# Graph attention over gathered edges: another order of the first loads and of the table of h, and another last group of edges

**Trace summary.** One profiled execution on the slowest core, in us unless ns is written; L12 is line 12 of the kernel. 1 busy time (PEld: TensorE's weight loads), 2 busy tenths in 40 slices (PEclk: granted clock), 3 DMA queues, 4 the chain that ended last, 5 costly groups with the idle time before them and its releaser, 6 DMA issues.

```text
span 175.3 us, 2554 instructions; the slowest of 8 cores (168.8 to 175.3 us)
## 1 busy us (share of the span) xinstructions
PE 136.9 (78%) x681; PEld 86.2 (49%) x681; DVE 111.1 (63%) x332; ACT 58.7 (33%) x104; POOL 51.5 (29%) x59
## 2 busy tenths in 40 slices
PE   0000199999895998778799988899999999999840
PEld 0000199974442334253478252655454644999830
DVE  0398936598288979998780797976546253121880
ACT  0036952654161542663610027303132222403100
POOL 0000760376076134710280375507260000000000
PEclk9999999999997899999995699999999999996995
DMA  4998999831015931100010085204110000000010
GB/s 109 239 314 259 361 349 257 273 116 51 9 32 124 381 122 46 36 23 4 2 47 15 2 262 203 60 0 43 19 50 14 0 2 2 4 0 4 17 35 12
DMA packets 4484, 17.08 MB, mean 97 GB/s; under 512 B 1024, under 2 KB 1952, under 8 KB 3824
## 3 DMA queue, kind: packets, MB, share of 16 engines
q1 hardware_dynamic: 2880, 12.19, 22.4%
q0 software_dynamic: 1584, 4.66, 10.0%
HBM read 14.67 MB, written 2.18 MB: 96 GB/s over the span
## 4 chain that ended last, share of the span: by engine, by line
PE 54%; DVE 13%; DMA 13%; issue 7%; DVEq 4%; POOL 2%; SPq 2%; ACT 1%; ACTq 0%
PE ps_x L650 16%; DMA weights<-weights_in 10%; PE ps_sum L691 5%; PE ps_x L731 4%; DVE top_idx L977 4%; PE ps_sum L849 4%; PE ps_scoreT L656 3%; DMA h_edge<-h_table,edge_col 3%; PE ps_misc L720 3%; PE ps_scoreT L662 3%; PE ps_scoreT L824 2%; DVE relu_z L1028 2%; PE ps_hT L640 2%; DVE cand_val L956 2%; POOL h_edge L435 2%
## 5 line engine op out<-in xcount | busy, mean ns | idle before, releaser
L435 POOL DMA_INDIRECT h_edge<-h_table,edge_col x44 | 43.1, 980 | 53.7 <-DVEq L1008 25.2
L650 PE MATMUL ps_x<-hT,weights 128*128 128x512 f32 x88 | 46.8, 648 | 4.5 <-issue 2.0
L1028 DVE TENSOR_TENSOR relu_z<-ps_x,neg_x1T 128x512 f32<-128x512 f32 x44 | 29.4, 686 | 22.6 <-PE ps_x L650 21.2
L650 PEld LDWEIGHTS ps_x<-hT,weights 128*128 128x128 f32 x88 | 16.1, 203 | 18.3 <-issue 18.3
L824 PE MATMUL ps_scoreT<-weights 128*128 128x1 f32 x16 | 3.5, 352 | 21.1 <-DMA weights<-weights_in 21.1
L496 ACT ACTIVATE scoreT<-ps_scoreT 128x512 f32<-128x512 f32 x11 | 6.6, 598 | 38.6 <-PE ps_scoreT L662 38.2
L977 DVE FIND_INDEX8 top_idx<-best,adj 128x8 uint32<-128x3328 f32 (+1 forms) x6 | 17.1, 2849 | 0.0
L956 DVE MAX8 cand_val<-adj 128x8 f32<-128x416 f32 (+2 forms) x35 | 14.1, 474 | 0.9 <-issue 0.9
L824 PEld LDWEIGHTS ps_scoreT<-weights 128*128 128x128 f32 x16 | 3.5, 330 | 21.1 <-issue 21.1
L691 PE MATMUL ps_sum<-prob_ring,h_edge 128*128 128x64 f32 (+1 forms) x88 | 11.5, 274 | 1.0 <-DVE prob_ring L1051 0.8
L691 PEld LDWEIGHTS ps_sum<-prob_ring,h_edge 128*128 128x128 f32 x88 | 10.7, 191 | 3.0 <-issue 3.0
(11 more groups left out here) (173 smaller groups left out, 186.7 us busy)
## 6 DMA issues: line engine op xcount, KB each, us to landing
adj<-adj_in SPq DMA_DIRECT2D x3, 1664.0 KB, 13.7
h_table<-h_all SPq DMA_DIRECT2D x2, 576.0 KB, 5.7
weights<-weights_in SPq DMA_DIRECT2D x1, 1026.0 KB, 16.8
x_all<-x_in SPq DMA_DIRECT2D x1, 832.0 KB, 6.3
const<-const_in SPq DMA_DIRECT2D x1, 710.0 KB, 12.1
h_edge<-h_table,edge_col POOLq DMA_INDIRECT x44
x_all<-x_in SPq DMA_DIRECT2D x1, 576.0 KB, 8.4
last_weights<-last_in SPq DMA_DIRECT2D x1, 576.0 KB, 8.4
```

Of the source, the lines that this page charges most:

```text
L435: pool.indirect_dma_start(h_edge[b][:, c, :], None, h_table, bass.IndirectOffsetOnAxis(ap=edge_col[b][:, c:c + 1], axis=0)).then_inc(s_gat ...
L650: T.matmul(ps_x2[s % XR][:], w2[:, h * D:(h + 1) * D], hT[g % 2][:], start=True, stop=True).then_inc(s_x2, 1)
L1028: V.tensor_tensor(relu_z[s % ZB][:].rearrange("p (u s) -> p u s", s=slot), ps_x2[s % XR][:].rearrange("p (u s) -> p u s", s=slot), units[: ...
```

**Starting point.**

| what | value |
|---|---|
| time, median of 3 runs | 177.86 us (176.96 to 178.91) |
| profiled execution | 176.83 us |
| its slowest core's span | 175.3 us (cores 168.8 to 175.3) |
| PE busy | 136.9 us, 78% |
| DVE busy | 111.1 us, 63% |
| ACT busy | 58.7 us, 33% |
| POOL busy | 51.5 us, 29% |
| the chain that ended last | PE 54%, DVE 13%, DMA 13%, issue 7%, DVEq 4% |

**Task.**

```python
def _gatv2_head(x, A_shape, w1, w2, a, Wlin):
    x1 = x @ w1
    x2 = x @ w2
    E = leaky_relu(x1[:, None, :] + x2[None, :, :], negative_slope=0.01)
    s = E @ a
    s = tanh(s / 8.0) * 8.0
    s = exp(s) * A_shape
    s = s / sum(s, axis=-1, keepdims=True)
    out = s @ x @ Wlin.T
    return leaky_relu(out, negative_slope=0.01)

# N = 3327 nodes, D = 128, 4 heads; adj is sparse, a few rows are dense
h = maximum(layernorm(x), 0.0)
heads = [_gatv2_head(h, adj, w1[k], w2[k], a[k], Wlin[k]) for k in range(4)]
out = x + concatenate(heads, axis=-1) @ w
```

**Change tried.** The first loads come in another order: x of the table in three pieces, the heavy tile's adjacency, the small part of the constants, x of the core's own rows, the weights. The table of h is written in three pieces (ScalarE normalises 21 of its 26 blocks, GpSimd 5) and the own rows are normalised and written last; the gathers wait for the table's three pieces alone. The second tile's adjacency is loaded behind the table, the third's once the first group is gathered, together with the rest of the constants. TensorE's dummy products fall from 6 to 2 and stand before the own rows' transposes, and the product that spreads lin1 over the edges moves into group 0. The second tile's second round (block 3) moves from the sixth to the last group, so the third data tile (T_B) is summed in one batch and the last sums to arrive are those of T_MID, which are multiplied by Wlin in a separate, accumulating product. VectorE's searches move accordingly.

```diff
@@ -69,19 +69,21 @@
...
-GROUPS = [(0, 0), (0, 1), (1, 0), (2, 0), (2, 1), (3, 0), (4, 0), (4, 1), (5, 0), (6, 0), (5, 1)]
+GROUPS = [(0, 0), (0, 1), (1, 0), (2, 0), (2, 1), (4, 0), (4, 1), (5, 0), (5, 1), (6, 0), (3, 0)]
...
-BATCHES = [(0, 1), (2,), (3, 4), (5,), (6, 7), (8,), (9,), (10,)]
+BATCHES = [(0, 1), (2,), (3, 4), (5, 6), (7, 8), (9,), (10,)]
...
-KEEP_BUSY = 6
-RUNS = [(T_HEAVY, (0, 1), 0, CH), (T_MID, (2, 3), 0, CH), (T_A, (4,), 0, CH), (T_B, (5,), 0, GC), (OV, (6,), 0, OV_CH),
-        (T_B, (7,), GC, CH)]
-RUN_B0, RUN_OV, RUN_LAST = 3, 4, 5
-SEQ = (T_MID, T_A, T_B, T_HEAVY)
-DEN = {T_HEAVY: 0, T_MID: 1, T_A: 2, OV: 3, T_B: 4}
+KEEP_BUSY = 2
+RUNS = [(T_HEAVY, (0, 1), 0, CH), (T_MID, (2,), 0, CH), (T_A, (3,), 0, CH), (T_B, (4,), 0, CH), (OV, (5,), 0, OV_CH),
+        (T_MID, (6,), 0, GC)]
+RUN_B, RUN_OV, RUN_LAST = 3, 4, 5
+SEQ = (T_A, T_B, T_MID, T_HEAVY)
+DEN = {T_HEAVY: 0, T_MID: 1, T_A: 2, T_B: 3, OV: 4}
+DEN_LAST = 5
+SPREADS = (0, 1, 2, 4, 5, 6, 3)
 PARTS = 8 // OV_SLOT
...
@@ -90,10 +92,11 @@
...
-C_IOTA = C_SLOTU + UPC
+C_REC = C_SLOTU + UPC
+C_LATER = C_REC + 4 * N_FIELDS
+C_IOTA = C_LATER
 C_TRI = C_IOTA + ROWS
-C_REC = C_TRI + P
-C_ONES = C_REC + 4 * N_FIELDS
+C_ONES = C_TRI + P
...
@@ -342,11 +346,13 @@
...
-        MISC = ["perm0", "perm1", "perm2", "perm3", "perm4", "ov_pos", "ov_rec", "perm5", "ov_hT", "perm6", "ov_x1",
-                "ov_lin1", "ov_edge_lin1", "bad", "den_first", "den_ov", "den_rows", "den_b1", "den_last"]
-        PIECES = ((17, XT), (0, 9), (9, 17))
-        PERM_AT = {1: 3, 3: 4, 5: 5, 6: 6}
-        EDGES_AT = {0: 2, 2: 3, 4: 4, 6: 5, 7: 6}
+        MISC = ["perm0", "perm1", "perm2", "perm4", "perm5", "ov_pos", "ov_rec", "ov_hT", "perm6", "ov_x1", "ov_lin1", "perm3",
+                "ov_edge_lin1", "bad", "den_first", "den_ov", "den_rows", "den_m1", "den_last"]
+        PIECES = ((0, 9), (9, 17), (17, XB), (XB, XT))
+        ACT_PART = ((0, 9), (9, 12), (17, XB), (XB, XT))
+        POOL_PART = (12, 17)
+        PERM_AT = {2: 4, 3: 5, 6: 6, 7: 3}
+        EDGES_AT = {0: 2, 3: 4, 4: 5, 7: 6, 8: 3}
         STEPS = NG * H
 
         def misc_no(use):
@@ -392,27 +398,38 @@
...
-            for z in range(len(PIECES)):
-                load_x(z)
...
+            def load_const(lo, hi, s):
+                sp.dma_start(const[:, lo:hi], const_in[:, lo:hi]).then_inc(s, 16)
+
+            def write_table(z):
+                lo, hi = PIECES[z]
+                sp.dma_start(h_table[0:NP, :].rearrange("(p b) d -> p b d", b=XB)[:, lo:hi, :],
+                             h_all[:, lo:hi, :]).then_inc(s_table, 16)
+
+            load_x(0)
+            load_x(1)
+            load_x(2)
             load_adj(T_HEAVY)
-            sp.dma_start(const[:], const_in).then_inc(s_const, 16)
+            load_const(0, C_LATER, s_const)
+            load_x(3)
             sp.dma_start(weights[:], weights_in).then_inc(s_w, 16)
+            sp.wait_ge(s_norm, 1)
+            write_table(0)
+            sp.wait_ge(s_norm, 2)
+            sp.wait_ge(s_norm_pool, 1)
+            write_table(1)
+            sp.wait_ge(s_norm, 3)
+            write_table(2)
             load_adj(T_MID)
-
-            for z, (lo, hi) in enumerate(PIECES):
-                if z < 2:
-                    sp.wait_ge(s_norm, z + 1)
-                else:
-                    sp.wait_ge(s_norm_last, 1)
-                sp.dma_start(h_table[0:NP, :].rearrange("(p b) d -> p b d", b=XB)[:, lo:min(hi, XB), :],
-                             h_all[:, lo:min(hi, XB), :]).then_inc(s_table, 16)
-                if hi == XT:
-                    sp.dma_start(h_table[NP:TABLE, :].rearrange("(t p) d -> p t d", p=P),
-                                 h_all[:, XB:XT, :]).then_inc(s_table, 16)
+            sp.wait_ge(s_norm, 4)
+            sp.dma_start(h_table[NP:TABLE, :].rearrange("(t p) d -> p t d", p=P),
+                         h_all[:, XB:XT, :]).then_inc(s_table_units, 16)
+            sp.wait_ge(s_gather[0][0], GC * 16)
             load_adj(T_A)
+            load_const(C_LATER, C_END, s_const_later)
 
             sp.wait_ge(s_gather[1][0], GC * 16)
             load_adj(T_B)
@@ -427,27 +444,28 @@
             def gather(g):
 
                 b, half = GROUPS[g]
-                pool.wait_ge(s_idx, b + 1)
+                pool.wait_ge(s_idx, SPREADS.index(b) + 1)
...
+                        h_edge[b][:, c, :], None, h_table[0:NP, :],
...
-            lo, hi = PIECES[2]
-            pool.wait_ge(s_rstd, 3)
+            lo, hi = POOL_PART
+            pool.wait_ge(s_rstd, 2)
...
-            nc.gpsimd.tensor_scalar(h_all[:, lo:hi, :], h_all[:, lo:hi, :], 0.0, None, ALU.max).then_inc(s_norm_last, 1)
-            pool.wait_ge(s_table, 4 * 16)
+            nc.gpsimd.tensor_scalar(h_all[:, lo:hi, :], h_all[:, lo:hi, :], 0.0, None, ALU.max).then_inc(s_norm_pool, 1)
+            pool.wait_ge(s_table, 3 * 16)
...
             pool.wait_ge(s_ovrec, 1)
+            pool.wait_ge(s_table_units, 16)
...
                 sums = ps_sum[:].rearrange("p (c h u) -> p h c u", c=n_chunks, h=H)[:, :, lo:hi, :]
-                if t in (T_MID, T_A, T_B):
+                if r == RUN_LAST:
+                    to = last_sum[:]
...
                              ACT.Copy, scale=SLOPE).then_inc(s_slope, 1)
 
             act.wait_ge(s_eps, 1)
+            S.activation(sqrt_dump[:], eps_c[:], ACT.Sqrt)
             deviations(0)
+            act.wait_ge(s_rstd, 1)
+            lo, hi = ACT_PART[0]
+            normalise(lo, hi - 4)
             deviations(1)
-            act.wait_ge(s_rstd, 1)
-
-            normalise(XB, XT)
+            normalise(hi - 4, hi).then_inc(s_norm, 1)
+            act.wait_ge(s_rstd, 2)
+            normalise(*ACT_PART[1]).then_inc(s_norm, 1)
             deviations(2)
-            normalise(PIECES[0][0], XB).then_inc(s_norm, 1)
-            act.wait_ge(s_rstd, 2)
-            normalise(*PIECES[1]).then_inc(s_norm, 1)
+            act.wait_ge(s_rstd, 3)
+            normalise(*ACT_PART[2]).then_inc(s_norm, 1)
+            deviations(3)
+            act.wait_ge(s_rstd, 4)
+            normalise(*ACT_PART[3]).then_inc(s_norm, 1)
             act.wait_ge(s_units_ps, 1)
             S.activation(hT_unit[:, 0:4, :].rearrange("p t u -> p (t u)"), ps_hT[:], ACT.Copy).then_inc(s_units, 1)
             for t in range(4):
                 act.wait_ge(s_x1_ps, t + 1)
                 S.activation(neg_x1T[t][:].rearrange("p h u -> p (h u)"), ps_x2[t % 2][:], ACT.Copy,
                              scale=-1.0).then_inc(s_x1, 1)
-                if t == 1:
-                    count(T_HEAVY, (0, 1))
+            copy_hT(0)
             act.wait_ge(s_el1_ps, 1)
             S.activation(edge_lin1[:, 0:4].rearrange("p t c h -> p (t c h)"), ps_score[:, 0:4 * CH * H],
                          ACT.Copy).then_inc(s_el1, 1)
-            count(T_MID, (0,))
-            copy_hT(0)
             for g in range(NG):
 
                 k = batch_ending(g - 3)
@@ -571,21 +594,25 @@
                 if r is not None:
                     copy_run(r)
                 if g == 1:
+                    count(T_MID, (0,))
+                if g == 2:
                     count(T_MID, (1,))
-                if g == 2:
+                if g == 3:
                     count(T_A, (0,))
-                if g == 3:
+                if g == 4:
...
                 if g == 6:
                     count(T_B, (1,))
                 if g:
                     copy_scoreT(g - 1)
                 if g == 10:
-                    copy_run(RUN_B0)
...
 
                 pe.wait_ge(s_den, 1)
-                for t in (T_MID, T_A, T_HEAVY):
...
@@ -801,13 +829,19 @@
...
-                if t in (T_MID, T_HEAVY):
+                if t in (T_B, T_HEAVY):
 
                     pe.wait_ge(s_relu, STEPS)
                 for h in range(H):
                     T.matmul(ps_lin[t][:, h * OUT_N[t]:(h + 1) * OUT_N[t]], wlinT[:, h * D:(h + 1) * D],
                              row_sum[:, h, OUT_AT[t]:OUT_AT[t] + OUT_N[t]], start=(h == 0), stop=False,
                              skip_group_check=True)
+
+            def last_times_wlin():
+                pe.wait_ge(s_evac, RUN_LAST + 1)
+                for h in range(H):
+                    T.matmul(ps_lin[T_MID][:, h * P:h * P + HU], wlinT[:, h * D:(h + 1) * D], last_sum[:, h, :], start=False,
+                             stop=False, skip_group_check=True)
 
...
-            pe.wait_ge(s_norm, 1)
+            perm(0)
+            for _ in range(KEEP_BUSY):
+                T.matmul(ps_sum[:], ident, w1, start=True, stop=True)
+            pe.wait_ge(s_norm, 4)
             for t in range(4):
                 last = T.transpose(ps_hT[:, t * P:(t + 1) * P], h_all[:, XB + t, :], ident)
             last.then_inc(s_units_ps, 1)
-            perm(0)
...
             x1(ps_x2[1], 1, s_x1_ps)
...
-            pe.wait_ge(s_l1, 4)
-            for t in range(4):
-                last = edge_lin1_of(t, ps_score[:, t * CH * H:(t + 1) * CH * H])
```

(118 more changed lines are left out.)

42 lines of the change are left out of this document (23 added, 19 removed).

**Forecast.** TensorE's chain was taken to bound the first stage, VectorE the first groups, TensorE later, both alternating last. 6 us earlier, less 2, 1 and nearly 1, about 3 gained with some slack recovered: 174.4 us, between 170.8 and 178.2.

**Effect.** Run time went up by 6.7%.

The changed kernel takes 189.11 us (median of 10 runs, 187.37 to 191.63) against 178.31 us (median of 10 runs) of the kernel before beside it: 1.067 times the time, 95% interval 1.058 to 1.075. In the profiled execution the slowest core's span went from 175.3 to 187.7 us, and all eight spans (177.8 to 187.7 us) are longer than the longest of before.

The account below looks back on a forecast made before the run.

Parts of the forecast that it names:

- The first stage starts the loop 6 us earlier: First stage: earlier weights and no dummies put TensorE's first loop product at about 40 us, 6 us earlier.
- 2 us go to VectorE: First four groups: the second tile's remaining maxima and a search swap make VectorE carry about 2 us more.
- 1 us to the late adjacency: First groups: the fourth tile's adjacency, loaded after the third group's gathers, may come 1 or 2 us late; 1 counted.
- Slack is won back in the middle: Behind group 4: the slack won lies under TensorE and some is recovered in the middle; no size given.
- The named terms: Whole kernel: 6 us earlier, less 2 of VectorE, 1 of waiting and nearly 1 at the end.
- The last stage costs one set of products more, 0.89 us: Last stage: one added set of products by Wlin, 0.89 us at most.
- The way to the other side: First groups: slow TensorE without dummies and VectorE's adjacency wait eat the 6 us, tail cost stays: 179 us; slower 0.13.

**Why the prediction was wrong.**

The main cause of the measured outcome is the new order of the groups with the last stage that belongs to it, and the largest single part of that is the last stage. With the new order and its last stage alone, on the old first stage, the kernel took 191.23 us against 178.81 us of the kernel before on the same chip; with the new loads, table and first stage alone it took 180.28 us. The prediction put 174.4 us, a gain of about 3 us; the changed kernel takes 189.11 against 178.31 us, a loss of 10.8.

Point by point, in means over the eight cores of a profiled execution:

- **The first stage starts the loop 6 us earlier.** Right for TensorE: weights at 17.0 instead of 21.0 us, first gather at 26.47 instead of 33.16, first product at 40.18 instead of 46.08 on the slowest cores, and 36.9 instead of 42.7 in the mean. Wrong for VectorE, which sets the pace of the first groups: its first comparison came only 3.1 us earlier. Ahead of the loop it waited 3.2 us in the mean, and on every core, for the second tile's adjacency, which the change loads behind the table. The prediction put this wait at nothing. On cores 0 to 4 TensorE was ready first, and VectorE went from its own search into the first comparison without a pause. No run took this wait away.
- **Of this, 2 us go to VectorE and 1 us to the late adjacency, 3 us remain.** The two prices were about right: from the first comparison to group 4 the changed kernel needs 40.7 us against 37.9, 2.8 more, of which 1.0 is the mean wait for the fourth tile's adjacency. They were taken from a lead of 6 us that VectorE never had, so some 0.4 us is left at group 4. With the fourth tile's adjacency loaded early, group 4 started 0.6 us earlier. With the new order on the old first stage the same wait was 4.3 us in the mean and group 4 was 4.9 us late.
- **Slack is won back in the middle.** Wrong. The named terms add up to 2.1 us and the 174.4 us stand for 3.5 below the 177.86 us of before, so more than 1 us of the forecast rested on this slack, which had no row. Between the starts of groups 6 and 7 the changed kernel needs 15.8 us, not 11.5. Group 7's rows are gathered behind those of the overflow tile (records, two gathers, index search), and TensorE waited 4.8 us for them on core 0. That the search taken out of group 5 so became a wait is argued from the traces, not tried. On top of it GpSimd stood still for 1.5 to 3.1 us more than before ahead of the second of the overflow tile's gathers, in all eight cores, while 8 KB of instructions were loaded: the change gives it five blocks to normalise instead of eight, three instructions fewer, and so the load fell between the two gathers. With three memsets put in at its start the stop was gone and the stretch took 13.9 us. This stop belongs to the new first stage, since it is there with that alone and not with the new order alone. And TensorE, after its wait, was granted 1.2 GHz for about 7 us; with the wait filled by four dummy products (and six more in groups 1 and 2) the same stretch took 13.3 us. These two gains were measured each by itself; that they add up isn't shown. From group 7 to the last comparison another 1.3 us are lost, which nothing here explains.
- **The last stage costs one set of products more, 0.89 us.** This is the term that was mis-sized most: from the last comparison to the first result it is 21.6 instead of 16.8 us, 4.8 us more, and the run with the new order alone has 4.7 of them. Part is work and part is the clock. With the very same product moved ahead of the sums of weights the stage took 19.6 us, about 2 less, and its time at 1.2 GHz fell from 8.5 to 4.2 us. The table below sets the cores of all profiles side by side: with the same 3.4 us at 1.2 GHz the stage takes 19.3 us instead of 17.0, so 2.3 of the 4.8 us are work and the other 2.5 go with the clock. Of the work, the product itself is 1.0 us (with it left out, the stage is that much shorter at the same time at 1.2 GHz); by rows of core 0 the rest is 0.8 us of a weighted sum that now lies between the last comparison and the last scores, and some 0.4 us of two more products each in the sums of weights and of rows.
- **The way to the other side, dummies gone, slow TensorE, late adjacency: 179 us.** The direction and the clock were right, the place was not. In the first groups the slow clock costs little: from group 2 to group 4 the three cores of the changed kernel with 2.6 to 5.7 us of it at 1.2 GHz and a wait for the fourth adjacency took 21.7 us, the five others 20.8, one of them with 3.4 us at 1.2 GHz, and dummies in the waits of groups 1 and 2 did not bring group 4 forward. It costs where TensorE sets the pace, between groups 6 and 7 and in the last stage.

The last stage, from the last comparison to the first result, by core: its length in us for each amount of it that lay at 1.2 GHz, with the number of cores. The row of the changed kernel holds it and three more with the same last stage (fourth adjacency loaded early, TensorE's waits filled, GpSimd's program shifted); their means are 20.9 to 22.3 us.

| last stage | none at 1.2 GHz | 3.4 us | 6.8 us | 10.2 us | 12.1 to 12.8 us |
|---|---|---|---|---|---|
| before | 15.5 (1) | 17.0 to 17.1 (7) | | | |
| first stage's part alone | | 17.2 to 17.3 (7) | 18.8 (1) | | |
| changed | | 19.3 (3) | 20.8 to 20.9 (11) | 22.4 (13) | 23.3 to 23.5 (5) |
| order of groups alone | | | 20.8 to 20.9 (6) | | 23.2 to 23.5 (2) |
| product earlier (one more core: 20.3 with 6.0) | | 19.2 to 19.3 (6) | 20.9 (1) | | |
| product left out | | 18.3 (2) | 19.9 to 20.0 (6) | | |

So in a given kernel the time at 1.2 GHz tells the length of the stage within 0.2 us. Where the product stands makes 0.1 us at the same time at 1.2 GHz; what moving it changed is that six of eight cores had no more than 3.4 us of it, where only 3 of 32 did with the product in its place.

The last stage on core 0, before (windows: stretch, length, busy PE, PEld, DVE, ACT, POOL, clock):

```profile
142.30:149.10 6.80, 6.55 (x49) 4.64 (x49) 1.71 (x6) 2.42 (x9) 0.00 (x0) 1.00 0.02 4
149.10:159.30 10.20, 10.19 (x76) 9.76 (x76) 2.46 (x9) 2.35 (x5) 0.00 (x0) 0.83 0.01 2
```

and after:

```profile
147.90:158.10 10.20, 9.89 (x83) 7.73 (x82) 2.49 (x9) 3.85 (x11) 0.00 (x0) 1.00 0.01 2
158.10:168.30 10.20, 10.20 (x51) 9.90 (x51) 1.05 (x5) 0.88 (x3) 0.00 (x0) 0.50 0.00 1
```

TensorE is busy for 10.20 of 10.20 us in the last of these and yet passes only 51 instructions where the 10.19 busy us of before hold 76: the clock was 0.50 all the way, 1.2 GHz. What it did ahead of the fall and in it (timeline, core 0 after):

```profile
155.41 1.28 PE L811 MATMUL ps_misc<-den,const 16*128 16x32 f32 x10
156.63 1.10 PE L718 MATMUL ps_sum<-prob_ring,h_edge 128*128 128x64 f32 x8
...
159.07 1.62 PE L823 MATMUL ps_misc<-den_unit,ov_to_row 128*32 128x4 f32 x8
160.55 2.06 PE L836 MATMUL ps_scoreT<-row_sum,last_weights 128*128 128x128 f32 x8
162.40 1.75 PE L836 MATMUL ps_x<-row_sum,last_weights 128*128 128x32 f32 x8
```

The products just ahead of the fall and just behind it are narrow, 4 to 64 columns, each with a weight load of its own; from 160.55 us on products of 128 columns run at 1.2 GHz too. In the same kernel with the wide product moved ahead of them (core 0), the one low stretch is 3.4 us long, and what lies in it are products of 128 columns:

```profile
156.61 1.06 PE L836 MATMUL ps_x<-row_sum,last_weights 128*128 128x32 f32 x8
157.50 1.42 PE L801 MATMUL ps_hT<-ov_to_row,ov_lin 128*128 128x128 f32 x8
158.72 1.92 PE L801 MATMUL ps_x<-ov_to_row,ov_lin 128*128 128x128 f32 x8
```

```profile
158.20:161.60 3.40, 3.40 (x18) 3.14 (x18) 0.69 (x1) 1.14 (x3) 0.00 (x0) 0.50 0.02 5
```

That moving the product shortens the low stretch is shown. That the narrow products are what brings the clock down is only argued from these rows; what holds it there, with the products of 128 columns already running, stays open.

Over the whole kernel the time at 1.2 GHz rose from 16.2 to 35.4 us. The Trainium skill, "TensorE: Matmul & The Clock Gate", section "Terms", puts the penalty of a throttled stretch at about its length times the share of pulses held back; by it the 19.2 us more would cost about 9.6 us, an estimate. This case agrees in the last stage, where TensorE sets the pace: 3.4 us more at 1.2 GHz go with 1.4 to 1.6 us more of time, and 4.3 us less gave back about 2. In groups 1 to 4, where VectorE sets it, less time at 1.2 GHz gave back nothing, so the 9.6 us are rather a bound from above here, which no run tests over the whole kernel.

**What to carry to other kernels.**

Price work that is added to a last stage at the lower of TensorE's two rates as well as at the higher, and look whether a clock of 0.50 in the windows covers the place where it is put: here 0.89 us became 2.06 us, the same product some microseconds earlier took 1.06, and the whole stage was about 2 us shorter because less of it lay at 1.2 GHz. When a load is put behind others, look for every engine that reads it: here TensorE gained 6 us and VectorE, waiting for an adjacency, got 3.1 of them. When work is taken off an engine, look for the chain that runs beside it (here the overflow tile's gathers): if that sets the time, the gain turns into a wait, and a wait of TensorE can be paid a second time in the clock behind it. Try the parts of a combined change one by one: here one half was within 1% of neutral and the other carried the loss.

**What the hardware showed that was not expected.**

- TensorE's clock was at 1.2 GHz for 10.2 us on core 0 while the profile has it busy for 10.20 of 10.20 us; the busy share says nothing of it, only the clock column and the number of instructions do.
- With three instructions fewer in GpSimd's program the load of its next 8 KB of instructions moved from a long wait to between two gathers, which then started 2.8 to 4.4 us apart instead of 1.21 to 1.25, on every core. The Trainium skill, "Runtime: NRT & Kernel Launch", section "Instruction fetch mechanics", calls the cost of crossing into the next block of instructions mostly hidden; here it was not, and the measurement decides.
- On the four cores 4 to 7 of the changed kernel ScalarE stood idle for 4 to 8 us ahead of its third copy of x1, around 30 to 38 us, and for at most 1.8 us on the cores 0 to 3. It cost little: on cores 4 to 7 VectorE waited at most 1.0 us for the loop's first product. What held ScalarE there was not tried.
